# First pair of graphs taken one graph at a time, adj^T halves kept, prob transposed from 128 rows, new orders of work

**Trace summary.** One profiled execution on the slowest core, in us unless ns is written; L12 is line 12 of the kernel. 1 busy time (PEld: TensorE's weight loads), 2 busy tenths in 40 slices (PEclk: granted clock), 3 DMA queues, 4 the chain that ended last, 5 costly groups with the idle time before them and its releaser, 6 DMA issues.

```text
span 187.3 us, 4326 instructions; the slowest of 8 cores (185.6 to 187.3 us)
## 1 busy us (share of the span) xinstructions
PE 178.3 (95%) x1428; PEld 174.8 (93%) x1428; DVE 139.6 (75%) x468; ACT 122.1 (65%) x289; POOL 95.0 (51%) x171
## 2 busy tenths in 40 slices
PE   6588999999999999999999999999999999999992
PEld 6587999999999999999999999999999999999992
DVE  0496998989795968997886789776677666928463
ACT  3047889876659279657298796967686487556520
POOL 1144897387755964270325049450754558290262
PEclk9969999999999999999999999999999999999999
DMA  5899993000000000000000000000010100101113
GB/s 143 204 329 283 377 189 110 3 0 0 3 0 0 3 2 0 2 3 0 0 0 3 2 3 0 0 3 2 11 45 5 58 3 0 56 4 55 56 60 112
DMA packets 5061, 9.98 MB, mean 53 GB/s; under 512 B 688, under 2 KB 1840, under 8 KB 5040
## 3 DMA queue, kind: packets, MB, share of 16 engines
q1 hardware_dynamic: 4752, 9.31, 16.6%
q10 hardware_dynamic: 288, 0.39, 0.6%
HBM read 7.61 MB, written 2.10 MB: 52 GB/s over the span
## 4 chain that ended last, share of the span: by engine, by line
PE 85%; DVE 9%; DMA 3%; issue 0%; ACT 0%; POOL 0%; ACTq 0%; DVEq 0%; POOLq 0%
PE bank L855 22%; PE bank L856 21%; PE bank L857 21%; PE bank L969 8%; PE bank L872 5%; DMA given<-in_packed_dram 3%; PE bank L981 2%; DVE stats L623 2%; PE bank L1039 1%; DVE hT_lo_s L683 1%; DVE sage_y_lo_s L693 1%; PE bank L1028 1%; PE bank L1002 1%; DVE z_s L655 1%; DVE deg L661 1%; PE bank L993 1%
## 5 line engine op out<-in xcount | busy, mean ns | idle before, releaser
L355 POOL TENSOR_SCALAR var_eps<-mean_var 128x2 f32<-128x2 f32 x31 | 7.7, 250 | 59.5 <-DVE mean_var L631 58.9
L855 PE MATMUL bank<-w_hop_lo,hT_hi_s 128*128 128x256 f32 (+1 forms) x96 | 28.3, 295 | 0.0
L856 PE MATMUL bank<-w_hop_hi,hT_lo_s 128*128 128x256 f32 (+1 forms) x96 | 27.1, 282 | 0.0
L857 PE MATMUL bank<-w_hop_hi,hT_hi_s 128*128 128x256 f32 (+1 forms) x96 | 27.0, 281 | 0.0
L623 DVE BATCH_NORM_STATS2 stats<-given 128x6 f32<-128x256 f32 x64 | 23.6, 410 | 2.5 <-POOL given L395 2.5
L361 POOL TENSOR_TENSOR rstd<-var_eps,minus_half 128x2 f32<-128x2 f32 x31 | 22.4, 721 | 0.7
L474 ACT ACTIVATE z_s<-given,shift,rstd 128x256 f32<-128x256 f32 x32 | 17.5, 597 | 5.8 <-POOL shift L375 5.8
L461 ACT ACTIVATE hT_hi_s<-bank 128x512 fp32r<-128x512 f32 x24 | 14.4, 598 | 8.6 <-PE bank L872 7.3
L856 PEld LDWEIGHTS bank<-w_hop_hi,hT_lo_s 128*128 128x128 f32 x96 | 18.2, 189 | 0.0
L855 PEld LDWEIGHTS bank<-w_hop_lo,hT_hi_s 128*128 128x128 f32 x96 | 18.1, 189 | 0.0
L857 PEld LDWEIGHTS bank<-w_hop_hi,hT_hi_s 128*128 128x128 f32 x96 | 18.1, 188 | 0.0
(11 more groups left out here) (155 smaller groups left out, 659.1 us busy)
## 6 DMA issues: line engine op xcount, KB each, us to landing
given<-in_packed_dram SPq DMA_DIRECT2D x7, 512.0 KB, 11.8
out_dram<-given SPq DMA_DIRECT2D x7, 256.0 KB, 2.1
z_s<-in_packed_dram SPq DMA_DIRECT2D x4, 256.0 KB, 12.7
hid_s<-in_packed_dram SPq DMA_DIRECT2D x2, 256.0 KB, 14.0
floored_s<-in_packed_dram SPq DMA_DIRECT2D x2, 256.0 KB, 13.1
given<-in_packed_dram SPq DMA_DIRECT2D x3, 128.0 KB, 5.1
qkv_s<-in_packed_dram SPq DMA_DIRECT2D x1, 384.0 KB, 9.9
qkv_s<-in_packed_dram ACTq DMA_DIRECT2D x1, 256.0 KB, 3.6
```

Of the source, the lines that this page charges most:

```text
L855: nc.tensor.matmul(out_ap, lh, rl, start=start, stop=False, skip_group_check=True)
L856: nc.tensor.matmul(out_ap, ll, rh, start=False, stop=False, skip_group_check=True)
L857: return nc.tensor.matmul(out_ap, lh, rh, start=False, stop=stop, skip_group_check=True)
```

**Starting point.**

| | before |
|---|---|
| time, median of 3 (lowest to highest) | 188.65 us (188.35 to 188.86) |
| time of the profiled execution | 189.12 us |
| its span, slowest core (cores 185.6 to 187.3) | 187.3 us |
| busy TensorE / VectorE / ScalarE / GpSimd | 178.3 / 139.6 / 122.1 / 95.0 us |
| share of TensorE in the chain that ended last | 85% |
| HBM read / written | 7.61 / 2.10 MB |

**Reference program.**

```python
def layernorm(x): return (x - mean(x)) / sqrt(var(x) + 1e-5)
# 0: neighbour mean beside the node itself, one weight W (256 x 512)
h = relu(layernorm(x)); agg = (adj @ h) / max(rowsum(adj), 1e-6)
x = x + relu(concat(h, agg) @ W.T)
# 1: one softmax weight per node from q, k and adj, times v
h = relu(layernorm(x)); q, k = split(h @ W_qk.T); v = h @ W_v.T
w = softmax(sum((q @ k.T) / 8 * adj, axis=-1), over nodes); x = x + w * v
# 2: three graph convolutions
h = relu(layernorm(x))
h = relu(adj @ (h @ W1) + b1); h = relu(adj @ (h @ W2) + b2); x = x + adj @ (h @ W3) + b3
# 3: diffusion with attention, three hops
h = relu(layernorm(x)); Xw = h @ Wv + bv
a = adj * exp(leaky_relu(Xw @ aw_j + (Xw @ aw_i).T + ab)); t = a / (rowsum(a) + 1e-12)
x = x + relu(h @ Wk0 + bk0 + t @ h @ Wk1 + bk1 + t @ t @ h @ Wk2 + bk2)
```

**Change tried.** Pair 0 runs statistics, scaling, transposing (one bank each) and both relu halves once per graph, with 20, 6 and 12 filling transposes at the start, between the graphs and ahead of the first product. The first weight is split in two halves of 128 rows, each by itself. adj of pair 0 is now issued ahead of the first weight, x of pair 1 in a load of its own ahead of the second weight, and adj and adj^T of pair 1 behind it. The halves of adj^T are kept in 8 buffers and read again by layer 2, so that the second making (adj2_hi, adj2_lo) is gone. The softmax rows lie in a zeroed 128x128 tile, all of which is transposed. All lists of steps are new, and a smaller scratch for software DMA is asked for.

```diff
-WARM_UP = 38
-WARM_UP_FIRST_PRODUCT = 14
+WARM_UP, WARM_UP_BETWEEN, WARM_UP_PRODUCT = 20, 6, 12
 DEPTH = {
-    "prob": 2, "z0": 2, "hT0": 3, "adjT_split": 2, ...  "adjT_again": 3, ...
+    "prob": 2, "z0": 2, "hT0": 3, "adjT_split": 8, ...
 TENSOR = """
-    turn0/0.0 sage_y/0.1 turn0/1.2 sage1/0.3 sage0/0.4 turn0/2.5 sage_y/1.6 sage_y/2.7 turn0/3.0 sage1/1.1 sage0/1.2
+    turn_first/0.0 turn_first/1.1 sage_y/0.2 turn0/1.3 sage1/0.4 sage0/0.5 turn0/2.6 sage_y/1.7 sage_y/2.0 sage1/1.1
...
 SCALAR = """
-    split/0 turn0/0 split/1 adj_hi/0 adj_hi/1 scale0/1 sage_y/0 turn0/1 scale0/2 sage1/0 sage0/0 turn0/2 adj_hi/2
+    turn_first/0 adj_hi/0 split_first/0 split_first/1 split/1 adj_hi/1 turn_first/1 scale0/1 sage_y/0 split/2 turn0/1
...
 VECTOR = """
-    degree/0 stats0/0 split/0 moments0/0 first_variance/0 degree_inv/0 scale0/0 stats0/1 degree/1 moments0/1 turn0/0
-    split/1 degree_inv/1 stats0/2 degree/2 degree_inv/2 moments0/2 sage_y/0 stats0/3 moments0/3 turn0/1 degree/3
+    degree/0 first_stats/0 degree_inv/0 first_scale/0 first_stats/1 split_first/0 first_scale/1 stats0/1 moments0/1
+    turn_first/0 split_first/1 degree/1 degree_inv/1 turn_first/1 split/1 stats0/2 moments0/2 degree/2 sage_y/0
...
-        adjT_again = split_slots("adjT_again", [P, 2, P])
-        prob = slots("prob", [2, P])
+        prob = slots("prob", [P, P])
...
-            load_given(1)
+            sp.dma_start(given_sb[1][:, 0:2 * feat], rows_of("x1")).then_inc(x_second_landed, DMA_INC)
             load_weight(1)
+            sp.dma_start(given_sb[1][:, 2 * feat:], rows_of("adj1")).then_inc(adj_second_landed, DMA_INC)
             load_given(2)
...
-            act.dma_start(stage[0], rows_of("w0")).then_inc(w_landed[0], DMA_INC)
             act.dma_start(adj_sb[0].rearrange("p g m -> p (g m)"), rows_of("adj0")
                           ).then_inc(adj_first_landed, DMA_INC)
+            act.dma_start(stage[0], rows_of("w0")).then_inc(w_landed[0], DMA_INC)
...
+            def first_weight_lo(c):
+                dve.wait_ge(w_first_hi, c + 1)
+                nc.vector.tensor_tensor(w_agg[1][:, c, :], w_stage[0][:, c, :], w_agg[0][:, c, :].bitcast(F32),
+                                        ALU.subtract).then_inc(w_first_lo, 1)
...
+            def first_stats(g):
+                dve.wait_ge(x_first_landed[g], DMA_INC)
+                nc.vector.bn_stats(stats[0][0][:, g, :], xs[0][:, g, :]).then_inc(got["first_stats"], 1)
+                dve.wait_ge(got["first_stats"], g + 1)
+                nc.vector.bn_aggr(mean_var[0][0][:, g, :], stats[0][0][:, g, :]).then_inc(got["first_moments"], 1)
+                dve.wait_ge(got["first_moments"], g + 1)
+                nc.vector.tensor_scalar(var_eps[0][0][:, g:g + 1], mean_var[0][0][:, g, 1:2], LAYERNORM_EPS, None,
                                         ALU.add).then_inc(got["first_var_eps"], 1)
...
+            def scale_first(g):
+                dve.wait_ge(got["first_rstd"], g + 1)
                 dve.wait_ge(got["deg_floor"], 1)
...
+                nc.vector.tensor_scalar(z[0][0][:, g, :], xs[0][:, g, :], mean_var[0][0][:, g, 0:1],
+                                        rstd_deg[0][:, g:g + 1], ALU.subtract, ALU.mult).then_inc(got["first_z"], 1)
...
+            def turn_first(g):
+                if g:
+                    keep_warm(WARM_UP_BETWEEN)
+                free_bank("turn_first", g)
+                pe.wait_ge(got["first_z"], g + 1)
+                v = view("turn_first", g, fc, P)
+                for c in range(fc):
+                    last = nc.tensor.transpose(v[:, c, :], z[0][0][:, g, c * P:(c + 1) * P], ident[:])
+                last.then_inc(mm["turn_first"], 1)
+
+            def aggregate_first():
...
+                keep_warm(WARM_UP_PRODUCT)
+                free_bank("sage_y", 0)
+                v = view("sage_y", 0, 2, feat)
+                for g in range(2):
+                    pe.wait_ge(read["turn_first"], g + 1)
+                    for c in range(fc):
+                        pe.wait_ge(w_first_lo, c + 1)
+                        last = product(v[:, g, :], pick(hT[0][0], g, c), pick(w_agg, c), start=c == 0, stop=c == fc - 1)
+                last.then_inc(mm["sage_y"], 1)
...
-                    pe.wait_ge(got["adjT_again"], j + 1)
+                    pe.wait_ge(got["adjT_split"], j + 1)
                     pe.wait_ge(read["supp3"], j + 1)
-                    product(view(step, j, feat), pick(adjT_again[j], g),
+                    product(view(step, j, feat), pick(adjT_split[j], g),
...
-                nc.tensor.transpose(view("prob_col", j, 2), prob[j][:], ident[0:2, 0:2]).then_inc(mm["prob_col"], 1)
+                nc.tensor.transpose(view("prob_col", j, P), prob[j][:], ident[:]).then_inc(mm["prob_col"], 1)
```

More of the change, by code:

```diff
@@ L38 @@
[L38 to L47, removed]
@@ new lines @@
+    turn0/3.2 sage0/1.3 sage1/2.4 turn0/4.5 sage0/2.6 sage_y/3.7 turn1/0.0 att_w/0.1 qkv0/0.2 sage_y/4.3 qkv1/0.4
+    sage0/3.5 turn0/5.6 turn1/1.7 sage1/3.0 adj_k/0.1 sage1/4.2 sage0/4.3 turn1/2.4 logit_row/0.5 qkv0/1.6 qkv1/1.7
+    prob_col/0.0 sage_y/5.1 qkv0/2.2 adj_k/1.3 qkv1/2.4 turn0/6.5 logit_row/1.6 sage0/5.7 turn0/7.0 turn1/3.1
+    sage1/5.2 adj_k/2.3 sage_y/6.4 near1/0.5 qkv0/3.6 qkv1/3.7 prob_col/1.0 logit_row/2.1 sage1/6.2 turn1/4.3 hid1/0.4
+    sage_y/7.5 adj_k/3.6 qkv1/4.7 sage0/6.0 prob_col/2.1 logit_row/3.2 qkv0/4.3 near2/0.4 near1/1.5 sage1/7.6
@@ L56 @@
[L56 to L65, removed]
@@ new lines @@
+    split/3 adj_hi/5 sage1/3 sage0/3 split/4 split/5 softmax/0 turn1/2 adj_hi/6 sage1/4 sage0/4 qkv1/1 scale0/6 qkv0/1
+    sage_y/5 scale0/7 turn0/6 softmax/1 qkv0/2 sage0/5 qkv1/2 turn1/3 turn0/7 scale2/0 sage_y/6 near1/0 sage1/5
+    turn1/4 softmax/2 sage1/6 qkv1/3 qkv0/3 adj_hi/7 split/6 hid1/0 sage_y/7 scale2/1 softmax/3 near2/0 qkv1/4 sage0/6
+    qkv0/4 sage1/7 turn1/5 near1/1 hid2/0 hid2_hi/0 sage0/7 scale2/2 softmax/4 qkv0/5 hid1/1 qkv1/5 near1/2 split/7
+    near2/1 scale2/3 supp3/0 softmax/5 turn1/6 near1/3 hid1/2 hid2/1 hid2_hi/1 near2/2 qkv1/6 qkv0/6 scale2/4 supp3/1
@@ new lines @@
+    hid1/3 turn1/7 hid2/2 scale3/0 hid2_hi/2 near2/3 softmax/6 qkv0/7 turn3/0 split/8 near1/4 supp3/2 hid2/3 hid2_hi/3
+    scale2/5 hid1/4 qkv1/7 diff_y1/0 near1/5 near2/4 diff_y0/0 scale2/6 scale3/1 supp3/3 att_rows/0 softmax/7
+    exponent/0 turn3/1 hid1/5 hid2/4 near1/6 hid2_hi/4 scale3/2 diff_y1/1 near2/5 diff_y0/1 supp3/4 att_rows/1 turn3/2
+    transition/0 exponent/1 hid2/5 hid2_hi/5 hid1/6 trans/0 diff_y0/2 transition/1 diff_y1/2 near2/6 diff_z/0 scale3/3
+    scale2/7 att_rows/2 supp3/5 exponent/2 trans/1 hid2/6 near1/7 turn3/3 hid2_hi/6 scale3/4 transition/2 diff_z/1
@@ new lines @@
+    diff_y0/3 hid1/7 trans/2 supp3/6 turn3/4 att_rows/3 diff_y1/3 exponent/3 scale3/5 diff_z/2 near2/7 diff_y1/4
+    diff_y0/4 transition/3 turn3/5 att_rows/4 exponent/4 trans/3 hid2/7 hid2_hi/7 diff_y0/5 scale3/6 transition/4
+    diff_z/3 diff_y1/5 att_rows/5 exponent/5 supp3/7 trans/4 turn3/6 transition/5 trans/5 diff_z/4 scale3/7 att_rows/6
+    exponent/6 turn3/7 transition/6 diff_y1/6 diff_y0/6 diff_z/5 trans/6 diff_y1/7 att_rows/7 exponent/7 diff_y0/7
+    transition/7 trans/7 diff_z/6 diff_z/7
@@ L80 @@
[L80 to L93, removed]
-    att_col0/3 att_col1/3 alpha/2 near1/7 row_inv/2 moments3/4 supp3/5 diffuse1/1 diff_y0/3 diff_y1/3 hid2/6 gcn1/5
@@ L100 @@
-    diff_y0/7 alpha/7 row_inv/7 diffuse1/5 trans/7 diff_z/6 diffuse0/5 diff_z/7 diffuse1/6 diffuse0/6 diffuse0/7 y0/7
-    diffuse1/7 y1/7
+    degree/0 first_stats/0 degree_inv/0 first_scale/0 first_stats/1 split_first/0 first_scale/1 stats0/1 moments0/1
+    turn_first/0 split_first/1 degree/1 degree_inv/1 turn_first/1 split/1 stats0/2 moments0/2 degree/2 sage_y/0
+    degree_inv/2 turn0/1 stats0/3 degree/3 moments0/3 degree_inv/3 degree/4 turn0/2 stats0/4 sage_y/1 moments0/4
+    degree_inv/4 sage_y/2 stats0/5 stats1/0 moments0/5 moments1/0 turn0/3 degree/5 degree_inv/5 scale1/0 split/2
@@ new lines @@
+    stats0/6 turn1/0 turn0/4 stats1/1 degree/6 moments1/1 moments0/6 degree_inv/6 stats1/2 moments1/2 split_att/0
+    sage_y/3 scale1/1 scale1/2 sage_y/4 turn1/1 turn0/5 stats0/7 split/3 adj_k/0 logit_row/0 degree/7 degree_inv/7
+    quotient/0 moments0/7 split/4 turn1/2 prob_col/0 stats1/3 attend/0 moments1/3 stats2/0 adj_k/1 sage_y/5 moments2/0
+    logit_row/1 scale1/3 turn0/6 split/5 turn1/3 stats1/4 moments1/4 adj_k/2 turn0/7 sage_y/6 quotient/1 near1/0
+    scale1/4 logit_row/2 prob_col/1 attend/1 stats1/5 stats2/1 moments2/1 turn1/4 moments1/5 quotient/2 adj_k/3 hid1/0
@@ new lines @@
+    scale1/5 logit_row/3 sage_y/7 prob_col/2 attend/2 near2/0 quotient/3 stats2/2 adj_k/4 moments2/2 near1/1
+    prob_col/3 attend/3 stats1/6 turn1/5 logit_row/4 stats2/3 moments1/6 moments2/3 split/6 hid1/1 quotient/4 hid2/0
+    near1/2 stats1/7 scale1/6 moments1/7 near2/1 adj_k/5 supp3/0 logit_row/5 prob_col/4 attend/4 hid1/2 quotient/5
```

(105 more changed lines are left out.)

128 lines of the change are left out of this document (62 added, 66 removed).

**Outcome.** The kernel now needs 1.1% less time.

The changed kernel takes 186.48 us (median of 9, 185.80 to 188.23) against 188.65 us: 0.9894 of the time, 95% interval 0.9862 to 0.9926, or 2.2 us less. Forecast were 185.0 us and 3.6 us less; the time lies in the range, the gain is 60% of what was summed. In some executions one die of the chip runs at a lower clock and some per cent longer; all medians and intervals here are over the others.

A forecast was written before the change was run, and what follows sets the result against it. TensorE was taken as nearly always busy between about 16 and 183 us, with a long wait of its own only at the start. Gains of 3.3 + 1.2 - 0.9 = 3.6 us gave 185.0 us, range 183.3 to 187.0.

The forecast's parts named there:

- The start: Before about 16 us: earlier x 1.2, weight split 0.6, second graph overlapped about 0.5, shorter filler about 1.0; 3.3 us gained.
- the part given back: VectorE, only 0.63 us free of 8 between 16 and 24 us, can't follow TensorE by the whole 3.3 us; 0.9 off.
- Its first link: At the start, adj issued first on ScalarE's queue and one graph's statistics starting the chain; 1.2 us gained.
- the new gate: At the start, x of graph 0 at about 5 to 5.5 us was expected to gate the chain.
- The prob transpose: On TensorE, 128 rows instead of 2 save half of the 0.33 us excess: 0.15 us x 8 = 1.2 us.
- The kept halves: Keeping the adjT halves saves ScalarE and GpSimd work, off the path; no gain counted.
- Clock: TensorE still idles after its shorter warm-up, so the clock, 0.68 over 12 to 16 us, falls again; no gain taken.
- The forecast of slower: New order starves TensorE behind VectorE or pair 1's later adj in 10 to 40 us, costing 4.5 us: 189.5 us; slower 0.04.

**Why the prediction was right in sign and range, and its gain 1.4 us too large.**

**Main cause of the measured gain.** The changed kernel is 2.2 us faster because TensorE's nearly gapless run from the third pair's transposes to its last product shrank from 164.70 to 162.19 us: 1.27 us by transposing prob, the softmax rows, from 128 rows (that part alone in the old kernel: 163.43 us for the run in the mean, and 187.48 us of time against 188.38 us), 0.67 us by keeping the halves of adj^T (both parts in the old kernel: 162.76 us for the run, 186.75 us of time in one execution), and the remaining 0.57 us by the new orders, which were not run alone. The start, which was to give most, gave nothing to the time: over 34 executions before and 9 after the fastest core went from a median of 185.05 to 182.4 us, 2.65 us, of which this run alone explains 2.5 us, and the slowest from 186.6 to 184.7 us, 1.9 us.

**The start, 3.3 us and 2.4 us after the part given back, is the step that failed.** Its first link came out, and by more than the 1.2 us forecast: adj of pair 0, the first pair, landed at 3.4 to 4.3 us instead of 6.1 to 6.7 us on the eight cores. The x of the first graph, expected to be the new gate at 5 to 5.5 us, was no gate: its statistics began at 3.75 to 4.63 us, right behind the degree and without a wait. The first product began at 10.36 instead of 13.07 us on the two slowest cores, 2.7 us earlier, but the core of before was a late one, and the prediction stopped its account there, whereas from there on the gain shrank. Over 24 cores with the old start and 16 with the new one, the median of the first product went from 12.03 to 10.41 us (1.6 us), of the transposes of pair 1, the second pair, from 14.45 to 13.34 us (1.1 us), of the third pair's from 17.66 to 16.88 us (0.8 us). The slowest core of an execution, which sets the time, reached the third pair at 17.70 to 18.87 us with the old start and at 18.35 and 19.47 us with the new one.

**Two things held the second pair.** The prediction took 0.9 us off because VectorE is nearly full between 16 and 24 us. There it was less busy than before (6.70 of 8 us on the slowest core, 7.37 before). On the cores without a late load VectorE did hold TensorE back, but at 8 to 12 us and by its order: it stood idle 1.07 us for ScalarE's high half of the first weight, with the scaling of pair 0's second graph and pair 1's statistics waiting behind that step, and was then busy 3.86 of the 4 us. TensorE waited 1.25 us for the second graph, and pair 1's statistics passed GpSimd only at 11.19 us. The load of pair 1's adj was not the limit there: with it taken out (pair 1 then uses pair 0's adj) these transposes began at 13.34 to 13.89 us, no earlier than the 13.11 to 13.35 us with the load.

On the other four cores loads were the limit, through lists that each engine takes in order. Pair 1's adj, which the change had put behind the second weight, came at 11.9 to 12.9 us. On one core it came at 12.88 us; ScalarE and VectorE had its users ahead of the eviction of pair 0's second graph, TensorE stood 2.50 us, and the granted clock fell to 0.66 for the 4 us from 16 us on. On the slowest core TensorE waited 0.94 us at 28 us for the attention weight, loaded behind two pairs and two weights and now used earlier, and the clock fell to 0.76 and 0.82 in the next two stretches of 4 us: an estimated 2.6 us in all. With the attention weight loaded earlier, the run behind the third pair's transposes was 162.2 us on all eight cores and the time 185.92 us; with the load of pair 1's adj taken out as well, the latest core reached the third pair at 17.65 us instead of 19.47 us, and the time was 185.62 us. The intervals of these two and of the changed kernel overlap; the traces show the waits gone, the times alone do not separate the three. Moving pair 1's adj to the end of ScalarE's short queue instead gave 186.12 us: on its slowest core adj^T of pair 0 then came at 8.38 us, and the second graph's scaling stood behind it. The Trainium skill, "DMA: Bandwidth & Descriptors", section "Issuing engines are not separate DMA queues", says that loads started by different engines end on the same 16 DMA engines and interleave; this run agrees, as the DMA share was 0.94 between 8 and 12 us on its slowest core and another load was late.

**The prob transpose, 1.2 us forecast, measured 1.27 us: the mechanism was right, the size in part luck.** The cost of a small transpose is not its two columns but what stands around it. With 2 rows the transpose and the first product behind it took 0.47 us at one place in the trace, with 128 rows 0.24 us. That is 0.23 us a transpose where the prediction took 0.15 us, half of the excess, without a row for the half. Over the eight places the saving is 1.84 us. The run got 1.27 us because 0.46 us went into two waits of TensorE, for ScalarE at 43 us and for GpSimd at 53 us, that were not there with the slower transposes. The Trainium skill, "TensorEngine Tiling (Array Packing)", section "Key Properties", says that a change of the tiling mode drains TensorE; the trace shows the longer interval around a weight load of 2 rows, which fits, and not the drain itself.

**The kept halves were said to be off the path; they gave 0.67 us.** In the kernel before they were off it: TensorE was busy 19.98 of 20 us between 40 and 60 us. Once the transposes of prob were shorter they were on it: of the 0.67 us, 0.46 us are the two waits just named, which are gone on all eight cores when the second making of the halves leaves the lists of ScalarE and GpSimd (20.00 of 20 us). ScalarE and GpSimd are busy 65% and 51% of the span of the kernel before, so it was less their load than the place of these steps in lists taken in order; that the steps delayed just these two operands is argued from the lists. Where the other 0.2 us come from is not shown.

**Clock.** That the clock would fall in the start and give no gain was half right. Of the profiled kernel's cores five keep 1.00 from 4 to 24 us, and three (3, 6 and 7) show 0.68, 0.66 and 0.72 in their lowest stretch of 4 us between 8 and 20 us; before, it was five and three as well (0.62 to 0.68 from 12 to 16 us). Where it fell, a wait of TensorE stood ahead of it.

**The forecast of slower** would have needed 4.5 us of starvation between 10 and 40 us. Starvation there was the right danger, and pair 1's adj was named as its source; on the core where it came last the third pair was reached 2.7 us later than on an undisturbed one.

**What to carry to other kernels.**

A start is worth what the next stage can take: follow the account past the first product to the second pair's operands, and look up the place of each of their loads in the queue. In lists taken in order, a step that waits for a load or for another engine should not stand ahead of one whose data is already there. Add up a saving at its own places and compare it with what the whole stretch gained: here most of the difference was two new waits, and relieving the engines that ended them, half idle on average, gave it back. Where the time is that of the slowest of several cores, read all cores: the fastest shows what the change can give, the slowest which load is late, and a stretch that is the same on all cores to 0.1 us measures a part of 0.5 us that the time can't resolve.

**What the runs showed of the hardware.**

- Loads arrive unevenly on cores that issue the same ones. Between 8 and 10 us of the changed kernel, core 2 and core 6:

```profile
8.00:10.00 2.00, 1.09 (x10) 1.09 (x11) 1.93 (x8) 0.82 (x2) 0.11 (x1) 1.00 0.91 314
...
8.00:10.00 2.00, 0.88 (x8) 0.89 (x9) 1.81 (x8) 1.02 (x3) 0.00 (x0) 1.00 0.41 132
```

  314 GB/s against 132 GB/s, with the DMA engines busy 0.91 and 0.41 of the time though loads were waiting. Which cores it hits changes from run to run (core 4 with 132 GB/s when the attention weight was moved). The cause was not found.
- A wait of 0.94 us at 28 us was followed by a clock of 0.76 over 4 us on one core; on another, 0.7 us for the same load was followed by 1.00. In these runs the cost of a short wait was not fixed.
- With its neighbours, products of 128 rows, a transpose from 2 rows took 0.19 to 0.25 us longer than one from a zeroed tile of 128 rows, at each of eight places.
